# Key sums of the second self-attention: the probabilities of two key tiles added on VectorE ahead of the product with ones

## The chip, the cores and the metric

The kernel runs on one core of one Trainium2 chip. The metric is the device time of one execution in microseconds (us), the median of several runs. The core has TensorE (PE in the profile, with weight loads as PEld), VectorE (DVE), ScalarE (ACT), GpSimd (POOL) and SyncE (SP), each of which takes its instructions in the order in which the program hands them over, and waits at semaphores for the others.

## The reference, cut to what matters

The whole kernel is four layers of attention and feed-forward on x of shape 16 x 256 x 128 (batch, tokens, channels). The change is in the self-attention of layer 1 (16 heads of 32 channels), and in constants that are built at the start.

```python
x = _ln(xx, ln1_g, ln1_b)
# _mha(x, x, ..., causal=True):
xn = _ln(x, lnx_g, lnx_b)
yn = _ln(y, lny_g, lny_b)
q = jnp.einsum('bsc,hcd->bhsd', xn, wq)
k = jnp.einsum('btc,hcd->bhtd', yn, wk)
v = jnp.einsum('btc,hcd->bhtd', yn, wv)
a = jax.nn.softmax(jnp.einsum('bhsd,bhtd->bhst', q, k) * D ** (-0.5), axis=-1)
...
mask = (jnp.arange(t)[None, :] > jnp.arange(s)[:, None]).astype(a.dtype)
a = a * mask
o = jnp.einsum('bhst,bhtd->bhsd', a, v)
...
x_out = x + o @ li1_w + li1_b
```

The softmax runs over all 256 keys, and only then is the mask applied. So the denominator, the key sum, needs every probability of a query, while the weighted values need only the keys that come after the query.

## The kernel before, in words

`wide_self_attention` (from line 608, names `own_...` in the profile) walks over 16 batches. A batch n has four groups of four heads; a group's scores lie in PSUM as `SC` with keys on the partitions: four heads x (two key tiles x 256 queries). ScalarE takes their exponential into `prob[gr % 2]` (line 829, two halves), GpSimd writes the masked diagonal blocks into `kept` (`mask`, line 743), and TensorE's `weigh(n, gr, p)` makes of it one PSUM bank `O` (`own_heads`): columns 256 to 511 the key sums, columns 0 to 255 the weighted values, each head in a strip of 32 partitions.

In `weigh`, the key sums come first: for each of the two key tiles and each of the four heads a product of `ones_at` with 128 keys x 256 queries (line 948), eight in all, which wait only for the exponentials. Then comes the wait for the masks, and twelve products of V with 128 queries each (line 955). In fp32 each product stands as two MATMUL records in the trace. ScalarE copies the finished bank to `osb` (`heads`, line 834), which frees it.

The order of the work is written out by hand for each engine in its `body(n, p)`, and it overlaps neighbours: the body of batch n on TensorE makes the scores of n, the estimates of n + 1 (`piece`, line 914, a bf16 estimate of the scores from which VectorE takes maxima, line 672), the last group of n - 1, and the projections of n + 2. The places that the prediction speaks of:

- VectorE: `piece(n+1, 0)`, `piece(n+1, 1)`, `reciprocal(n-1)` (line 677, waits for GpSimd's `add_sums`, line 756), `piece(n+1, 2)`, the layer norm step `gather`, `normalise(n-1)` (lines 681 and 684), `piece(n+1, 3)`, the steps `centre` and `scale`, `piece(n+1, 4)`, `gather2`, `final(n-1)`, `piece(n+1, 5)`, `apply`, `piece(n+1, 6)`, `piece(n+1, 7)`.
- TensorE: ... `spread(n-1)` (line 966, waits for the reciprocal), `piece(n+1, 3)`, `transposed(n+2)` (line 887, which writes the bank that VectorE's `piece(n+1, 3)` must have read), `weigh(n, 0)`, `scores(n, 2)` (lines 932 and 937), `piece(n+1, 4)`, `out(n-1)`, `weigh(n, 1)`, ...
- ScalarE's `exponent(n, gr)` overwrites `prob[gr % 2]` once `weigh` of two groups earlier has finished.

At the start, `prepare` lets GpSimd build constants while SyncE issues the loads. One of them, `sel_head` (lines 2280 and 2304), is read by nothing.

The stage before this one of the same build, `narrow_self_attention` (lines 240 to 559, layer 0's self-attention, in the trace from about 24 to 480 us), is not touched, but the prediction reads TensorE's clock there.

Of the kernel before, what the change touches and what calls it, by code (L numbers as in the profile page):

```python
# [14 lines left out]
P = 128  # L15
# [3 lines left out]
H = 16  # L19
# [588 lines left out]
def wide_self_attention(nc, g, name, cfg):  # L608
# [13 lines left out]
    with ExitStack() as ctx:  # L622
        s = sem_space(nc, ctx, name, LN_SEMS + " f_full f_free m0_full m0_free m1_full m1_free h_full h_free scores_ready "
                      "exp_done masked low_ready recip_done heads_normed ones_ready bias_added summed")
# [10 lines left out]
        prob = [a(f"prob{i}", [P, 4, 512]) for i in range(2)]  # L635
        kept = [a(f"kept{i}", [P, 4, 2, P]) for i in range(2)]
# [17 lines left out]
        def _(dve):  # L654
# [19 lines left out]

            def reciprocal(n):
                dve.wait_ge(s.summed, 3 * (n + 1))
                dve.reciprocal(rec[:, :], total[:, :]).then_inc(s.recip_done, 1)
# [22 lines left out]
            def body(n, p):  # L700
                nx, last = has(n, 1), has(n, -1)
                gather, centre, scale, gather2, apply = (ln_steps(dve, s, g, cfg, n + 3, 1 - p) if has(n, 3)
                                                         else [lambda: None] * 5)
                if nx:
                    piece(n + 1, 0)
                    piece(n + 1, 1)
                if last:
                    reciprocal(n - 1)
                if nx:
                    piece(n + 1, 2)  # L710
                gather()
                if last:
                    normalise(n - 1)
                if nx:
                    piece(n + 1, 3)
                centre()
                scale()
                if nx:
                    piece(n + 1, 4)
                gather2()  # L720
                if last:
                    final(n - 1, 1 - p)
                if nx:
                    piece(n + 1, 5)
                apply()
                if nx:
                    piece(n + 1, 6)
                    piece(n + 1, 7)

# [149 lines left out]
        def _(pe):  # L879
# [62 lines left out]
            def weigh(n, gr, p):  # L942
                pr = prob[gr % 2]
                pe.wait_ge(s.exp_done, NEX * n + 2 * (gr + 1))
                wait(pe, s.h_free, h(f"w{gr}", n))
                for t in range(NT):
                    for i in range(4):
                        pe.matmul(O[STRIPS[i], T:2 * T], ones_at[:, gr, :], pr[:, i, t * T:(t + 1) * T],
                                  start=(t == 0), stop=False, skip_group_check=True)
                pe.wait_ge(s.masked, NEX * n + 2 * (gr + 1))  # L950
                if gr == 0:
                    pe.wait_ge(s.f_free, f("v1", n) + 1)
                for t, q, src in ((0, 0, kept[gr % 2][:, :, 0, :]), (1, 0, pr[:, :, T:T + P]), (1, 1, kept[gr % 2][:, :, 1, :])):
                    for i in range(4):
                        mm = pe.matmul(O[STRIPS[i], q * P:(q + 1) * P],
                                       V[p][:, t, gr * P + SLOT * i:gr * P + SLOT * (i + 1)], src[:, i, :],
                                       start=False, stop=(q == 1), skip_group_check=True)
                mm.then_inc(s.h_full, 1)
# [1300 lines left out]
def prepare(nc, g, w, dram):  # L2259

    with ExitStack() as ctx:
# [13 lines left out]
        def _(pool):  # L2275
# [4 lines left out]
            pool.memset(g.sel_head[:, :, :], 1.0)  # L2280
# [19 lines left out]
            for ident in (g.ident, g.identh):  # L2300
# [3 lines left out]
            keep(g.sel_head[:, :, :].rearrange("p (g j) k -> p g j k", g=G), ALU.is_equal, 0.0, 0,  # L2304
                 [[-HG, G], [-(SLOT + 1), HG], [0, P]], 1)
# [155 lines left out]
def build(nc, dram, cols, rows):  # L2461

    with ExitStack() as ctx:
# [22 lines left out]
        g.sel_head, g.sel_pair = sb("sel_head", [P, H, P], BF16), sb("sel_pair", [P, PAIRS, P], BF16)  # L2486
# [222 lines left out]
```

## Time and profile before

| what | us |
|---|---|
| median of three runs | 3108.93 (3107.56 to 3120.47) |
| the profiled execution | 3109.3 |
| its span, first to last instruction | 3107.6 |
| second self-attention, in the span | about 1040 to 1515 |
| the eight products with ones of all groups (line 948), time in which one runs | 69.0, 1024 records |
| the products with V (line 955), its two forms' times added | 78.1, 1536 records |
| TensorE busy over the whole span | 2417.4 (78%) |
| VectorE busy over the whole span | 1767.6 (57%) |

A busy time is the union of the instructions' intervals. Four products in four different strips run at the same time, so 16 records of 0.38 us take about 0.9 us and not 6. Idle time stands at the instruction that ended it, with the engine and line that it waited for. PEclk is the granted share of TensorE's full clock of 2.4 GHz; it has two levels, 1.0 and 0.5.

### The profile page before, as it was taken

Reading aid. Unit: us, or ns where it says so; the run is one execution under the profiler, and the core shown is the slowest. Engines: PE = TensorE matmul, PEld = TensorE weight load, DVE = VectorE, ACT = ScalarE, POOL = GpSimd, SP = SyncE. Lnnn points to the kernel's source line nnn. Section 1 sums busy time; section 2 is a strip of 40 time slices with the busy share of each in tenths; the row PEclk is TensorE's granted clock in tenths of the full one; section 3 lists DMA queues with packets and bytes.
Section 4 is the critical chain, followed back from the end, with each engine's and each line's share of the span. In section 5 each row is a group of like instructions: output and inputs, shape, how many; then the busy total and the mean of one; then the engine's idle time right before and its main releaser. Section 6 shows DMA issues by size and latency. Waiting matters only on the chain. (4 is left out here: it accounts for less than half of the span.)

```text
span 3107.6 us, 55503 instructions
## 1 busy us (share of the span) xinstructions
PE 2417.4 (78%) x18951; PEld 1695.0 (55%) x18990; DVE 1767.6 (57%) x4808; ACT 981.8 (32%) x1745; POOL 650.6 (21%) x1126
## 2 busy tenths in 40 slices
PE   3777777995999588888769888788971229999947
PEld 1333335774666255555557666676751127777732
DVE  3444445655444455565336665475659975555559
ACT  1222222332222255555433332403322223333321
POOL 3222221001000244443331111531102320000010
PEclk9888888985999699999979999998975559999969
DMA  3000000000000000000000000000000000000000
GB/s 104 1 0 0 0 1 1 0 0 1 0 0 0 24 2 0 0 0 1 1 10 1 0 0 1 1 27 1 0 1 0 0 0 1 0 0 0 1 0 27
DMA packets 12084, 16.10 MB, mean 5 GB/s; under 512 B 2641, under 2 KB 7953, under 8 KB 11857
## 3 DMA queue, kind: packets, MB, share of 16 engines
q1 hardware_dynamic: 11984, 14.81, 1.5%
q8 instruction: 59, 0.97, 0.1%
q14 instruction: 41, 0.33, 0.0%
HBM read 12.71 MB, written 2.10 MB: 5 GB/s over the span
## 5 line engine op out<-in xcount | busy, mean ns | idle before, releaser
L672 DVE TENSOR_REDUCE own_top<-own_estimate 128x2 bf16<-128x512 f32 x256 | 165.7, 692 | 181.7 <-PE own_estimate L914 179.4
L150 POOL TENSOR_SCALAR veps<-mv 128x2 f32<-128x2 f32 x160 | 35.6, 222 | 1043.8 <-DVE mv L185 1042.6
L1434 PE MATMUL second_bank<-second_qT,second_kT 128*128 128x256 f32 x768 | 234.6, 401 | 0.0
L1448 PEld LDWEIGHTS second_bank<-second_V,second_prob 128*128 128x128 f32 x1536 | 190.7, 191 | 36.9 <-ACT second_prob L1328 14.2
L1448 PE MATMUL second_bank<-second_V,second_prob 128*128 128x66 f32 (+2 forms) x1536 | 203.4, 272 | 3.0 <-DVE second_osb L1172 1.4
L1328 ACT ACTIVATE second_prob<-second_bank 128x512 f32<-128x512 f32 x192 | 114.6, 597 | 278.8 <-PE second_bank L1434 278.8
L308 DVE TENSOR_REDUCE own_top<-own_estimate 128x2 bf16<-128x512 f32 (+1 forms) x192 | 123.7, 686 | 116.8 <-PE own_estimate L489 114.5
L1156 DVE TENSOR_REDUCE second_negmax<-second_bank 128x8 f32<-128x512 f32 x192 | 127.5, 687 | 61.4 <-PE second_bank L1410 40.2
L152 POOL TENSOR_TENSOR rstd<-veps,minus_half 128x2 f32<-128x2 f32 x192 | 143.5, 748 | 16.1
L422 ACT ACTIVATE own_prob<-own_scores 128x1024 f32<-128x1024 f32 x96 | 93.0, 1021 | 162.9 <-PE own_scores L513 162.9
L1434 PEld LDWEIGHTS second_bank<-second_qT,second_kT 128*128 128x128 f32 x768 | 123.1, 202 | 30.2 <-issue 4.7
L2167 PE MATMUL second_bank<-identh,second_kh 128*128 128x128 bf16 x128 | 16.5, 310 | 155.2 <-ACT second_kh L2133 155.2
L829 ACT ACTIVATE own_prob<-own_scores 128x1024 f32<-128x1024 f32 x128 | 124.1, 1021 | 41.6 <-PE own_scores L937 41.6
L362 POOL TENSOR_SCALAR_AFFINE_SELECT own_prob<-own_prob 128x512 f32<-128x512 f32 (+1 forms) x96 | 74.2, 788 | 265.4 <-ACT own_prob L422 265.3
L743 POOL TENSOR_SCALAR_AFFINE_SELECT own_kept<-own_prob 128x512 f32<-128x512 f32 x128 | 78.2, 634 | 182.7 <-ACT own_prob L829 182.7
L1433 PE MATMUL second_bank<-second_negmaxT,sel_pair 128*128 128x256 bf16 x384 | 108.9, 284 | 1.7 <-ACT second_negmaxT L1301 0.9
L2167 PEld LDWEIGHTS second_bank<-identh,second_kh 128*128 128x128 bf16 x128 | 12.3, 141 | 169.0 <-ACT second_kh L2133 169.0
L1941 PE MATMUL first_bank<-weights_first,first_prob 128*128 128x128 f32 (+1 forms) x576 | 100.6, 297 | 0.0
L1924 PE MATMUL first_bank<-XA,weights_first 128*128 (+3 forms) x288 | 89.1, 391 | 2.4 <-PEq L122 2.4
L312 DVE RECIPROCAL own_rec<-own_heads 128x256 f32<-128x256 f32 x16 | 28.1, 1758 | 109.8 <-PE own_heads L529 109.8
L482 PE MATMUL own_estimate<-causal,identh 128*128 128x256 bf16 (+1 forms) x192 | 48.4, 336 | 51.3 <-DVE own_top L308 42.9
L1883 DVE TENSOR_TENSOR first_prob<-first_yT,first_bank 128x256 f32<-128x256 f32 x96 | 40.4, 421 | 82.8 <-ACT first_yT L1908 82.8
(395 smaller groups left out, 5931.2 us busy)
## 6 DMA issues: line engine op xcount, KB each, us to landing
out_x<-X SPq DMA_DIRECT2D x16, 128.0 KB, 1.8
row_tile<-in_rows SPq DMA_DIRECT2D x1, 1728.0 KB, 13.8
weights_first<-in_L_w SPq DMA_DIRECT2D x3, 512.0 KB, 5.4
weights_first<-in_L_w SPq DMA_DIRECT2D x2, 256.0 KB, 4.7
weights_second<-in_L_w SPq DMA_DIRECT2D x2, 256.0 KB, 2.8
A<-in_L_q SPq DMA_DIRECT2D x1, 512.0 KB, 4.5
A<-in_L_o SPq DMA_DIRECT2D x1, 512.0 KB, 6.4
XA<-in_L_w SPq DMA_DIRECT2D x1, 512.0 KB, 6.5
```

The source lines that it names most:

```text
L152: pool.tensor_tensor(out=buf.rstd[k][:, :], in0=buf.veps[k][:, :], in1=buf.minus_half[:, :], op=ALU.pow).then_inc(rstd, 1)
L308: dve.tensor_reduce(dst, src, AX_X, ALU.max, negate=True).then_inc(s.max_free, 1)
L422: act.activation(prob[r][:, 2 * half:2 * half + 2, :], SC[:, 2 * half:2 * half + 2, :], ACT.Exp, scale=cfg.scale).then_inc(s.exp_done, 1)
L672: dve.tensor_reduce(top[:, :, 2 * (i % 2) + b, i // 2], two_groups(MX[b]), AX_X, ALU.max, negate=True).then_inc(free, 1)
L829: act.activation(prob[gr % 2][:, 2 * half:2 * half + 2, :], SC[:, 2 * half:2 * half + 2, :], ACT.Exp, scale=cfg.scale).then_inc(s.exp_done, 1)
L1156: dve.tensor_reduce(g.negmax[:, qt, 8 * half:8 * half + 8], MX[i % 2][:, 0:512].rearrange("p (h k) -> p h k", h=8), AX_X, ALU.max, negate= ...
L1328: act.activation(g.prob[e % 3][:, :], SC[e % 2][:, :], ACT.Exp, scale=cfg.scale).then_inc(s.exp_done, 1)
L1433: pe.matmul(out, g.sel_pair[:, j, :], g.negmaxT[p][:, :], start=True, stop=False)
L1434: last = pe.matmul(out, g.kmask[p][:, j * P:(j + 1) * P], qT[p][:, j * NO // PAIRS, :], start=False, stop=True)
L1448: last = pe.matmul(O[qt][:, (j % PU) * w:(j % PU + 1) * w], g.prob[e % 3][:, i * T + qt * P:i * T + (qt + 1) * P], V[p][:, j, :, :].rearra ...
L1924: pe.matmul(HB[u % 3][0:r, 0:T], w1, x, start=True, stop=True)
L1941: last = pe.matmul(Y[p][:, t * P:(t + 1) * P], g.prob[u % 3][0:r, t * P:(t + 1) * P], w2, start=(u == 0 and t == 0), stop=(u == U - 1), sk ...
```

## The change

1. VectorE gets a step `add_tiles(n, gr)`: once the exponentials of a group are done it adds the two key tiles of `prob` into a new buffer `both[gr % 2]` (128 x 1024 fp32), four times per batch. Its places in VectorE's body are: behind the reciprocal, behind `scale`, behind `piece(n+1, 5)`, and at the end.
2. `weigh` waits for the masks first, makes the twelve products with V, then waits for the sum, and makes four products with ones instead of eight, at the end of the group's block.
3. `sel_head`, its memset and its selection are dropped.

```diff
+        both = [a(f"both{i}", [P, 4, T]) for i in range(2)]
...
+            def add_tiles(n, gr):
+                dve.wait_ge(s.exp_done, NEX * n + 2 * (gr + 1))
+                dve.tensor_tensor(out=both[gr % 2][:, :, :], in0=prob[gr % 2][:, :, 0:T], in1=prob[gr % 2][:, :, T:2 * T],
+                                  op=ALU.add).then_inc(s.added, 1)
...
                 if last:
                     reciprocal(n - 1)
+                add_tiles(n, 0)
                 if nx:
                     piece(n + 1, 2)
...
                 centre()
                 scale()
+                add_tiles(n, 1)
                 if nx:
                     piece(n + 1, 4)
...
                     piece(n + 1, 5)
+                add_tiles(n, 2)
                 apply()
                 if nx:
                     piece(n + 1, 6)
                     piece(n + 1, 7)
+                add_tiles(n, 3)
...
             def weigh(n, gr, p):
                 pr = prob[gr % 2]
-                pe.wait_ge(s.exp_done, NEX * n + 2 * (gr + 1))
+                pe.wait_ge(s.masked, NEX * n + 2 * (gr + 1))
                 wait(pe, s.h_free, h(f"w{gr}", n))
-                for t in range(NT):
-                    for i in range(4):
-                        pe.matmul(O[STRIPS[i], T:2 * T], ones_at[:, gr, :], pr[:, i, t * T:(t + 1) * T],
-                                  start=(t == 0), stop=False, skip_group_check=True)
-                pe.wait_ge(s.masked, NEX * n + 2 * (gr + 1))
                 if gr == 0:
                     pe.wait_ge(s.f_free, f("v1", n) + 1)
                 for t, q, src in ((0, 0, kept[gr % 2][:, :, 0, :]), (1, 0, pr[:, :, T:T + P]), (1, 1, kept[gr % 2][:, :, 1, :])):
                     for i in range(4):
-                        mm = pe.matmul(O[STRIPS[i], q * P:(q + 1) * P],
...
-                                       start=False, stop=(q == 1), skip_group_check=True)
+                        pe.matmul(O[STRIPS[i], q * P:(q + 1) * P],
...
+                                  start=(t == 0), stop=False, skip_group_check=True)
+                pe.wait_ge(s.added, G * n + gr + 1)
+                for i in range(4):
+                    mm = pe.matmul(O[STRIPS[i], T:2 * T], ones_at[:, gr, :], both[gr % 2][:, i, :],
+                                   start=False, stop=True, skip_group_check=True)
                 mm.then_inc(s.h_full, 1)
...
-            pool.memset(g.sel_head[:, :, :], 1.0)
...
-            keep(g.sel_head[:, :, :].rearrange("p (g j) k -> p g j k", g=G), ALU.is_equal, 0.0, 0,
-                 [[-HG, G], [-(SLOT + 1), HG], [0, P]], 1)
```

VectorE in the loop's body, from `piece(n+1, 1)` to `normalise(n-1)`, before (`own1_` are this stage's buffers, `estimate` the bank of a piece, `total` the key sums of n - 1):

```order
L672 TENSOR_REDUCE own1_top<-own1_estimate1 128x2
L676 ISA
L677 RECIPROCAL own1_rec<-own1_total 128x256
L671 REGISTER_ALU
L672 TENSOR_REDUCE own1_top<-own1_estimate0 128x2
```

and now (lines below `add_tiles` have moved by a few):

```order
L673 TENSOR_REDUCE own1_top<-own1_estimate1 128x2
L682 ISA
L683 RECIPROCAL own1_rec<-own1_total 128x256
L677 ISA
L678 TENSOR_TENSOR own1_both0<-own1_prob0 128x1024
L672 REGISTER_ALU
L673 TENSOR_REDUCE own1_top<-own1_estimate0 128x2
```

An addition of 1024 elements, with a wait of its own, now stands between the reciprocal and the maxima of `piece(n+1, 2)`, and so ahead of `normalise` and of `piece(n+1, 3)`.

TensorE in the loop's body, from `transposed(n+2)` to `scores(n, 2)`, before:

```order
L887 MATMUL own1_estimate0<-ident,xn1 128x128 x2
L60 REGISTER_ALU
L948 MATMUL own1_heads<-own1_prob0,own1_ones_at 32x256 x8
L952 ISA
L955 MATMUL own1_heads<-own1_kept0,own1_V1 32x128 x4
L955 MATMUL own1_heads<-own1_prob0,own1_V1 32x128 x4
L955 MATMUL own1_heads<-own1_kept0,own1_V1 32x128 x4
L60 REGISTER_ALU
L932 MATMUL own1_scores<-own1_shiftT1,own1_lane_sel 128x512 x4
```

and now:

```order
L897 MATMUL own1_estimate0<-ident,xn1 128x128 x2
L60 REGISTER_ALU
L957 ISA
L960 MATMUL own1_heads<-own1_kept0,own1_V1 32x128 x4
L960 MATMUL own1_heads<-own1_prob0,own1_V1 32x128 x4
L960 MATMUL own1_heads<-own1_kept0,own1_V1 32x128 x4
L963 ISA
L965 MATMUL own1_heads<-own1_both0,own1_ones_at 32x256 x4
L60 REGISTER_ALU
L942 MATMUL own1_scores<-own1_shiftT1,own1_lane_sel 128x512 x4
```

The eight products with ones have left the head of the block; four stand at its end, behind the wait for the sum (L963).

## Rows read from the trace of the kernel before

**Rows 1.** Timeline, TensorE: start us, us, engine line operation; first scores of two batches.

```profile
1095.82 0.39 PE L932 MATMUL own_scores<-own_shiftT,own_lane_sel 32*128 32x512 bf16 x4
...
1432.93 0.39 PE L932 MATMUL own_scores<-own_shiftT,own_lane_sel 32*128 32x512 bf16 x4
```

**Rows 2.** Busy time by stretch: us, busy (x) per engine, PEclk, DMA; the steady batches.

```profile
1100.00:1430.00 330.00, 290.52 (x3764) 185.82 (x3764) 195.19 (x404) 174.87 (x246) 140.46 (x236) 1.00 0.00 0
```

**Rows 3.** Timeline of one batch, TensorE from piece(n+1, 3) to scores(n, 2).

```profile
1217.73 0.39 PE L914 MATMUL own_estimate<-own_klow,own_qlow 32*128 32x256 bf16 x4
...
1219.50 0.44 PE L887 MATMUL own_estimate<-ident,xn 128*128 128x128 f32 x2 [1.38 <-DVE own_top L672]
...
1219.87 1.07 PE L948 MATMUL own_heads<-own_prob,own_ones_at 128*32 128x256 f32 x16
...
1220.75 0.40 PE L955 MATMUL own_heads<-own_kept,own_V 128*32 128x128 f32 x8
...
1221.52 0.39 PE L932 MATMUL own_scores<-own_shiftT,own_lane_sel 32*128 32x512 bf16 x4
```

**Rows 4.** Timeline of the same batch, VectorE and GpSimd around the reciprocal.

```profile
1212.73 1.29 DVE L672 TENSOR_REDUCE own_top<-own_estimate 128x2 bf16<-128x512 f32 x2 [1.74 <-PE own_estimate L914]
1212.85 0.72 POOL L756 TENSOR_TENSOR own_total<-own_total,own_osb 128x256 f32<-128x256 f32 x1
...
1213.93 1.74 DVE L677 RECIPROCAL own_rec<-own_total 128x256 f32<-128x256 f32 x1
...
1215.62 1.29 DVE L672 TENSOR_REDUCE own_top<-own_estimate 128x2 bf16<-128x512 f32 x2
...
1218.76 1.29 DVE L672 TENSOR_REDUCE own_top<-own_estimate 128x2 bf16<-128x512 f32 x2
```

**Rows 5.** Groups by line and form, VectorE: | busy us, mean ns | idle before.

```profile
L1141 DVE SCALAR_TENSOR_TENSOR first_kT<-first_bank,col_tile,head_mask 128x1024 f32<-128x1024 f32 x16 | 20.5, 1284 | 16.6 <-PE first_bank L1386 16.5
L1139 DVE TENSOR_TENSOR second_kT<-second_bank,head_mask 128x1024 f32<-128x1024 f32 x16 | 19.6, 1225 | 16.7 <-PE second_bank L1386 16.6
```

**Rows 6.** Timeline, VectorE at the places of the other three adds.

```profile
1209.69 1.30 DVE L672 TENSOR_REDUCE own_top<-own_estimate 128x2 bf16<-128x512 f32 x2 [2.98 <-PE own_estimate L914]
...
1223.03 1.29 DVE L672 TENSOR_REDUCE own_top<-own_estimate 128x2 bf16<-128x512 f32 x2 [1.75 <-PE own_estimate L914]
...
1229.38 0.60 DVE L191 TENSOR_SCALAR xn<-XA,mv,rstd 128x128 f32 x2 [1.10 <-POOL rstd L152]
```

**Rows 7.** Timeline, GpSimd: the masks of group 0 in the same batch.

```profile
1211.67 1.22 POOL L743 TENSOR_SCALAR_AFFINE_SELECT own_kept<-own_prob 128x512 f32<-128x512 f32 x2 [2.03 <-ACT own_prob L829]
```

**Rows 8.** Waits of TensorE between 60 and 460 us: waiter, waited for: total, times, longest.

```profile
PE own_front L469 <- DVE own_qm L297: 24.1, 14, 1.7
```

**Rows 9.** Busy time by stretch, narrow stage: PEclk is the third number from the end.

```profile
93.50:96.91 3.41, 3.41 (x40) 1.41 (x34) 1.29 (x2) 0.00 (x0) 2.04 (x4) 0.50 0.02 5
...
448.48:451.89 3.41, 3.41 (x40) 1.58 (x38) 1.29 (x2) 0.00 (x0) 1.18 (x2) 0.50 0.02 5
...
107.15:113.98 6.83, 5.01 (x34) 2.18 (x38) 1.21 (x2) 2.32 (x4) 0.40 (x1) 0.50 0.01 2
```

**Rows 10.** Timeline, TensorE: the 16 records of a group's scores, first and last batch.

```profile
1066.46 1.92 PE L937 MATMUL own_scores<-own_qT,own_kT 32*128 32x256 f32 x16
...
1487.17 1.03 PE L937 MATMUL own_scores<-own_qT,own_kT 32*128 32x256 f32 x16
```

**Rows 11.** Last batch: TensorE's wait for the reciprocal, and the clock around it.

```profile
1490.77 1.13 PE L966 MATMUL own_heads<-own_rec,own_spread_to 128*128 128x256 f32 x4 [2.57 <-DVE own_rec L677]
...
1488.20:1494.00 5.80, 3.22 (x37) 2.45 (x41) 3.14 (x3) 1.94 (x2) 2.64 (x5) 1.00 0.00 0
```

**Rows 12.** Timeline of the start: GpSimd's constants and SyncE's last load.

```profile
8.38 2.02 POOL L2295 TENSOR_SCALAR_AFFINE_SELECT sel_head<-sel_head 128x2048 bf16<-128x2048 bf16 x1
...
19.34 2.11 POOL L2321 TENSOR_TENSOR sel_expert<-sel_part 48x1024 bf16<-48x1024 bf16 x1
...
21.91 0.43 SPq L2270 DMA_DIRECT2D weights_second<-in_L_e  x1
```

More of the change, by code:

```diff
@@ L623, in wide_self_attention @@
         s = sem_space(nc, ctx, name, LN_SEMS + " f_full f_free m0_full m0_free m1_full m1_free h_full h_free scores_ready "
-                      "exp_done masked low_ready recip_done heads_normed ones_ready bias_added summed")
+                      "exp_done masked low_ready recip_done heads_normed ones_ready bias_added summed added")
         def a(what, shape, dt=F32):
@@ L954, in weigh @@
                     for i in range(4):
-                        mm = pe.matmul(O[STRIPS[i], q * P:(q + 1) * P],
-                                       V[p][:, t, gr * P + SLOT * i:gr * P + SLOT * (i + 1)], src[:, i, :],
-                                       start=False, stop=(q == 1), skip_group_check=True)
+                        pe.matmul(O[STRIPS[i], q * P:(q + 1) * P],
+                                  V[p][:, t, gr * P + SLOT * i:gr * P + SLOT * (i + 1)], src[:, i, :],
+                                  start=(t == 0), stop=False, skip_group_check=True)
[3 more added lines that the diff above has]
+                                   start=False, stop=True, skip_group_check=True)
                 mm.then_inc(s.h_full, 1)
@@ L2485, in build @@
         g.causal, g.ones = sb("causal", [P, P], BF16), sb("ones", [P, P])
-        g.sel_head, g.sel_pair = sb("sel_head", [P, H, P], BF16), sb("sel_pair", [P, PAIRS, P], BF16)
+        g.sel_pair = sb("sel_pair", [P, PAIRS, P], BF16)
         g.sel_expert = sb("sel_expert", [48, PAIRS, P], BF16)
```

## The prediction

> **What bounds the kernel now.** Only one stage changes, so I looked there alone: first at the rhythm of its batches, then at TensorE's share and clock, then at what ends TensorE's waits. Twelve batches follow each other in the same time: from 1095.82 to 1432.93 is 337.11, so 28.09 us a batch [rows 1]. Between 1100 and 1430 us TensorE is busy 290.5 of 330 us (88%) with the clock at its higher level throughout, VectorE 59%, the other two less [rows 2]. So TensorE bounds the stage, but not alone: once a batch it stands still for 1.38 us ahead of `transposed`, waiting for VectorE's first maximum of `piece(n+1, 3)` [rows 3]. Follow VectorE back from there: 1218.76, 1215.62, and the reciprocal from 1213.93 run one behind the other, with gather and normalise between and no idle time [rows 4]. At this place VectorE is the bound, and whatever is put into this chain moves `transposed`.
>
> **Part 1: half of the products with ones.** `weigh(n, 0)` runs from 1219.87 to the next block at 1221.52, 1.65 us; its eight products with ones take 0.88 us until the first product with V starts at 1220.75 [rows 3]. Four instead of eight save half, 0.44 us. Since the longer products now stand last, their tail may show behind the block: at most 1.07 - 0.88 = 0.19 us of it. I take 0.44, with 0.25 as the other end. Four such blocks a batch.
>
> **Part 2: the adds.** No row shows VectorE adding two tiles that both lie in SBUF. The nearest are two operations on 1024 fp32 elements with one tile from PSUM, 1.22 us and 1.28 us [rows 5]. I take 1.22, less 0.09 by which successive instructions overlap (1212.73 + 1.29 = 1214.02, and the next starts at 1213.93 [rows 4]): 1.13 us of the queue. Ends: 1.0 and 1.5.
>
> Three of the four find idle time in which they fit: 1.75 us ahead of `piece(n+1, 4)`, 1.10 us ahead of `apply`, 2.98 us ahead of the next batch's first piece [rows 6]. Add 2 is the tightest there, about 0.1 us over, and behind it only `piece(n+1, 6)` is late, whose bank TensorE wants a whole `weigh` later. Without that cover each would cost what add 0 costs.
>
> Add 0 has no cover. It stands in the chain above. The reciprocal itself can start earlier: `weigh(n-1, 3)` and hence `piece(n+1, 1)` come 0.44 us sooner, but GpSimd's total ends at 12.85 + 0.72 = 1213.57 and hangs on ScalarE, which does not move, so the gain there stops at 1213.61 instead of 1213.93: 0.32 us [rows 4]. `transposed` moves from 1219.50 by -0.32 + 1.13 = **+0.81 us**, to 1220.31. What stands behind it on TensorE is everything: `weigh(n, 0)` and the rest of the batch. Its wait grows too: `piece(n+1, 3)` needs the bank that VectorE frees at 1215.62 - 0.32 + 1.13 + 1.29 = 1217.72, so it starts about when it does now, and TensorE's idle time becomes 1.38 + 0.81 = 2.2 us.
>
> **Part 3: new waits.** The masks of group 0 end at 1212.89, `weigh(n, 0)` starts at 1219.87 [rows 3, 7]; the wait for masks at the head of the block costs nothing in the steady batches, and the sum of add 0 is there at about 1216.5. In the last batch, where nothing overlaps, the last group loses the 0.4 us for which its ones ran beside the masks.
>
> **Part 4: sel_head.** GpSimd's constants end at 19.34 + 2.11 = 21.45 us, SyncE issues its last load until 21.91 + 0.43 = 22.34 [rows 12]. SyncE is later, so 2.02 us of selection and the memset ahead of it go from beside it: 0, and at most 0.9 us if SyncE's end were not the later one in effect.
>
> **Sum at an unchanged clock.** Per steady batch +0.81 (add 0) - 3 x 0.44 (groups 0, 1, 2 behind it; the gain of group 3 is the 0.32 already counted) = -0.51. Twelve batches: -6.1. The other four batches (first, last three) have 16 blocks, 7.0 us at 0.44, of which the add and the last group's masks take something back; I take -3, ends -7 and 0. Against the profiled execution's 3109.3 that is 3100.
>
> **Part 5: the clock.** A longer wait of TensorE can lower its clock. In the narrow self-attention TensorE waits 14 times for 1.7 us ahead of line 469 [rows 8], and behind each of these waits the granted clock is 0.50 (1.2 GHz) for 3.41 us; the first and the last of the 14 stretches are shown [rows 9]. In our stage the wait of 1.38 us was followed by no fall in twelve batches [rows 2]. 2.2 us lies above 1.7. Against it: one wait of 2.57 us in the last batch, after which the clock stayed at 1.00 [rows 11]. With 14 of 15 waits above 1.7 us followed by a fall, I take ten falls in the twelve batches.
>
> Price of a fall: what TensorE does at the lower level takes 1.92 us against 1.03 [rows 10], so a stretch of 3.41 us does the work of 3.41 x 1.03 / 1.92 = 1.83 us and loses 1.58. TensorE is busy 88% there, so 1.4; behind `transposed` the blocks are dense, so I take 1.5. Ten falls: +15. 3100 + 15 = **3115**, and the median of before is 0.4 below its profiled execution, which changes nothing. The stage then gains on the products, gives two thirds back at add 0, and more than the rest at the clock.
>
> **Rivals.**
> - *The clock holds.* For it: the twelve waits of 1.38 and the one of 2.57 us at full clock in this very stage. Against it: the 14 of 14 in the narrow stage. Time 3100. The Trainium skill (TensorE: Matmul & The Clock Gate, section Why this matters for your kernels) warns of idle gaps between bursts of matmuls that are longer than the 2.2 us here, and by that rule this rival would be the outcome. The trace does not agree with it: falls stand behind waits of 1.7 us.
> - *Slower: the low stretch is twice as long.* In the narrow stage another kind of stretch lasts 6.83 us, with TensorE busy 5.01 of it [rows 9]. Its place would be `transposed` to `weigh(n, 1)`. Price: 5.01 x (1 - 1.03 / 1.92) = 2.3 to 2.9, say 2.6 a batch; 12 x (2.6 - 0.51) - 3 = +22, time 3131. It decides once TensorE waits again inside the first low stretch. Against it: from `weigh(n, 0)` on TensorE has work for several us without a wait.
> - *The add is cheaper than any row of its length*, 0.6 us: add 0 then costs 0.2, a batch -1.1, the wait is 1.6 us and the clock may hold: 3109.3 - 13 - 3 = 3093.
> - *The change does not do what it says*: the block shrinks by 0.2 us instead of 0.44, because loading weights or the tail sets its length. A batch then costs +0.2 ahead of the clock, with ten falls 3109.3 + 2.5 + 15 - 1 = 3126.
>
> **How the numbers follow.** Forecast 3115 with chance 0.58; clock holds 0.17; twice as long 0.13; cheap add 0.06; block shrinks little 0.06. The forecast alone spans 3107 (six falls) to 3124 (twelve falls, add at 1.5). The range of 8 in 10 leaves out the cheap add and most of the long stretches: 3097 to 3128. A measurement of this kernel can tell about 0.5%, 15.5 us: faster means under 3093.4, slower over 3124.5. Slower: most of the long stretches, half of the last rival and a tail of the forecast, 0.19. Faster: half of the cheap add and a little of the holding clock, 0.05. The rest, 0.76, is no change.
>
> **What would show it.** The timeline of a steady batch: four products with ones in about 0.43 us at the end of each block; the add at 1.2 us directly behind the reciprocal; the wait ahead of `transposed` at 2.2 us. The busy table by stretch: PEclk in 1100 to 1430 us at about 0.9 instead of 1.00. The distance of the first scores of two batches: 27.6 us where the clock holds, about 29 where it falls. If batches take 27.6 us all through, Part 5 was wrong; if they take 27 us or less, add 0 had cover that I did not see; if more than 30, the low stretches are long.

## The result, and the profile after

The median of 20 runs of the changed kernel is 3121.87 us (3111.93 to 3124.06), that of 20 runs of the kernel before beside them 3113.53 us (3107.56 to 3120.47). The ratio is 1.0023, 95% interval 1.0014 to 1.0032: 4 to 10 us slower, less than the 0.5% that the prediction takes as the least change to be told. The profiled execution took 3114.84 us, with a span of 3112.9 us; all rows of after below are from it. It is a short one: three of the 20 runs lie below 3115 us, the other 17 between 3119 and 3124.

The answer to [rows 1], timeline of TensorE (start us, us, engine line operation), the first scores of the same two batches:

```profile
1090.99 0.40 PE L942 MATMUL own_scores<-own_shiftT,own_lane_sel 32*128 32x512 bf16 x4
...
1436.49 0.40 PE L942 MATMUL own_scores<-own_shiftT,own_lane_sel 32*128 32x512 bf16 x4
```

345.50 us for twelve batches instead of 337.11. They are no longer alike: six take 27.95 to 28.07 us (mean 28.01), six 29.37 to 29.69 (mean 29.57). The answer to [rows 2], busy time by stretch (us, then PE, PEld, DVE, ACT, POOL, then PEclk): the steady batches, one of six short stretches in them, and two long ones at the last batch:

```profile
1100.00:1430.00 330.00, 274.15 (x3312) 172.62 (x3310) 247.82 (x442) 169.99 (x240) 152.76 (x229) 0.97 0.00 0
1133.26:1136.67 3.41, 3.41 (x42) 2.00 (x32) 1.93 (x4) 1.13 (x3) 0.00 (x0) 0.50 0.00 0
1484.84:1491.66 6.82, 6.02 (x66) 3.81 (x70) 1.30 (x2) 2.92 (x4) 1.21 (x3) 0.50 0.01 2
1508.73:1518.97 10.24, 6.14 (x40) 3.88 (x40) 2.87 (x3) 0.60 (x1) 1.63 (x3) 0.50 0.00 0
```

TensorE works 16 us less in this window, VectorE is up from 59% to 75%, and the clock is at 0.50 for 3.41 us in each of the six long batches (a fall, from here on). What ended TensorE's waits there (waiter, waited for: total, times, longest), against 16.6 us, 12 times, 1.4 of the same wait before:

```profile
PE own_estimate L897 <- DVE own_top L673: 24.5, 12, 2.0
...
PE own_estimate L924 <- DVE own_top L673: 8.8, 23, 0.5
```

The second line is new; before, the profile counts no such wait in this window. It holds two waits a batch: one of 0.30 us ahead of `piece(n+1, 3)`, and one of 0.46 that is shown below.

The answer to [rows 3, 4], timeline of a batch without a fall, VectorE and TensorE:

```profile
1240.95 1.75 DVE L683 RECIPROCAL own_rec<-own_total 128x256 f32<-128x256 f32 x1
...
1242.62 1.16 DVE L678 TENSOR_TENSOR own_both<-own_prob 128x1024 f32<-128x1024 f32 x1
...
1243.70 1.28 DVE L673 TENSOR_REDUCE own_top<-own_estimate 128x2 bf16<-128x512 f32 x2
...
1247.56 0.44 PE L897 MATMUL own_estimate<-ident,xn 128*128 128x128 f32 x2 [2.04 <-DVE own_top L673]
...
1247.93 0.43 PE L960 MATMUL own_heads<-own_kept,own_V 128*32 128x128 f32 x8
...
1248.61 0.61 PE L965 MATMUL own_heads<-own_both,own_ones_at 128*32 128x256 f32 x8
...
1249.16 0.40 PE L942 MATMUL own_scores<-own_shiftT,own_lane_sel 32*128 32x512 bf16 x4
```

The block of `weigh` lasts 1249.16 - 1247.93 = 1.23 us instead of 1.65. The add stands 1.08 us in the queue, and `transposed` waits 2.04 us instead of 1.38. So far this is the picture of the forecast. The same batch around add 2, with GpSimd, is not:

```profile
1255.40 1.21 DVE L678 TENSOR_TENSOR own_both<-own_prob 128x1024 f32<-128x1024 f32 x1
1255.45 1.24 POOL L150 TENSOR_SCALAR veps<-mv 128x2 f32<-128x2 f32 x1
...
1256.78 0.72 POOL L152 TENSOR_TENSOR rstd<-veps,minus_half 128x2 f32<-128x2 f32 x1
1257.46 1.22 POOL L753 TENSOR_SCALAR_AFFINE_SELECT own_kept<-own_prob 128x512 f32<-128x512 f32 x2
1257.60 1.16 DVE L191 TENSOR_SCALAR xn<-XA,mv,rstd 128x128 f32 x2 [0.99 <-POOL rstd L152]
...
1258.94 1.30 DVE L673 TENSOR_REDUCE own_top<-own_estimate 128x2 bf16<-128x512 f32 x2 [0.17 <-DVE xn L191]
...
1260.38 0.39 PE L924 MATMUL own_estimate<-own_klow,own_qlow 32*128 32x256 bf16 x4 [0.46 <-DVE own_top L673]
```

GpSimd's two-element operation `veps` (L150) takes 1.24 us, as in all twelve of these batches, where before it took 0.22 in each, and ends 0.08 us after the add. `rstd` comes later by that, `apply` (L191) therefore starts beside the masks and takes 1.16 us instead of the 0.60 of [rows 6], and TensorE waits 0.46 us for a bank that used to be free.

The last batch is also new. Before, timeline of GpSimd and TensorE at the last group:

```profile
1502.64 1.22 POOL L743 TENSOR_SCALAR_AFFINE_SELECT own_kept<-own_prob 128x512 f32<-128x512 f32 x2 [1.77 <-ACT own_prob L829]
1503.14 1.07 PE L948 MATMUL own_heads<-own_prob,own_ones_at 128*32 128x256 f32 x16 [0.96 <-ACT own_osb L834]
...
1504.00 0.43 PE L955 MATMUL own_heads<-own_kept,own_V 128*32 128x128 f32 x8
...
1504.44 0.43 PE L955 MATMUL own_heads<-own_kept,own_V 128*32 128x128 f32 x8
...
1508.22 1.13 PE L966 MATMUL own_heads<-own_rec,own_spread_to 128*128 128x256 f32 x4 [3.36 <-DVE own_rec L677]
...
1517.45 0.66 PE L1654 MATMUL second_bank<-ident,xn 128*128 128x128 f32 x2 [4.34 <-DVE xn L191]
```

And after, with VectorE's add; L1663 is the next stage's first product, as L1654 above:

```profile
1506.64 1.23 DVE L678 TENSOR_TENSOR own_both<-own_prob 128x1024 f32<-128x1024 f32 x1 [2.59 <-ACT own_prob L839]
1506.74 2.21 POOL L753 TENSOR_SCALAR_AFFINE_SELECT own_kept<-own_prob 128x512 f32<-128x512 f32 x2 [1.50 <-ACT own_prob L839]
...
1509.01 0.65 PE L960 MATMUL own_heads<-own_kept,own_V 128*32 128x128 f32 x8 [3.11 <-POOL own_kept L753]
...
1510.28 1.08 PE L965 MATMUL own_heads<-own_both,own_ones_at 128*32 128x256 f32 x8
...
1525.74 0.62 PE L1663 MATMUL second_bank<-ident,xn 128*128 128x128 f32 x2 [4.33 <-DVE xn L191]
```

The masks take 2.21 instead of 1.22 us beside the add, TensorE waits 3.11 us for them, and the clock is at 0.50 for some 20 us from just ahead of this batch on, in three stretches, two of them shown above; before, it stayed at 1.00 until 1516.86. From the first scores of the last batch to the next stage: 1525.74 - 1486.01 = 39.73 us, against 1517.45 - 1483.65 = 33.80. Of these 5.93 us more, 1.36 come ahead of the last group. The last group, from the end of the block before it (its start less the wait ahead of it) to its own end, takes 1511.36 - 1505.90 = 5.46 us instead of 1504.87 - 1502.18 = 2.69, so 2.77 more. From there to the next stage it is 14.38 instead of 12.58, so 1.80 more, with the same waits as before and a lower clock.

**Where the time went**, in the profiled executions: the twelve batches +8.4 (six falls of 1.56, less 12 x 0.08), the first and the two ahead of the last -1.3, the last +5.9; the stage +13.0 in all (451.4 to 464.4). The whole execution shows only +5.5, because the untouched stages ahead and behind came out 7.4 us shorter. They scatter by as much: in the executions shown here this stage begins anywhere between 1057.65 and 1068.56 us. The median difference of 8.3 us lies between the two.

### The profile page after: what moved, and what is told of

It reads as the page before. It is cut to its first block and busy times, and to the rows that moved or that the text cites. A ratio compares the mean times of both kernels' runs of the same rounds, so it can differ in the third digit from the quotient of the medians.

```text
span 3112.9 us, 54667 instructions
## 1 busy us (share of the span) xinstructions
PE 2403.6 (77%) x18478; PEld 1681.7 (54%) x18478; DVE 1845.7 (59%) x4872; ACT 981.1 (32%) x1745; POOL 668.6 (21%) x1124
## 5 line engine op out<-in xcount | busy, mean ns | idle before, releaser
L150 POOL TENSOR_SCALAR veps<-mv 128x2 f32<-128x2 f32 x160 | 48.6, 304 | 1044.8 <-DVE mv L185 1043.7
L2176 PE MATMUL second_bank<-identh,second_kh 128*128 128x128 bf16 x128 | 16.6, 311 | 155.4 <-ACT second_kh L2142 155.4
```

## The experiments

Each edit is made to the changed kernel or, where it says so, to the kernel before or to another kernel of this section. "Steady" is the distance of batches 1 to 12, by the first scores; "stage" goes from the first scores of batch 0 to the next stage's first product. Both are from one profiled execution. The ratio compares all runs of a kernel with runs of before beside them; these medians of before lie between 3111.5 and 3118.8 us, so only ratios are compared from kernel to kernel. `half_ones` and `memset2` leave keys out of the key sums and are there for their times alone.

| kernel | ratio, 95% interval | steady, without fall / with | falls in 12 | last batch | stage |
|---|---|---|---|---|---|
| before | 1 | 28.09 / - | 0 | 33.8 | 451.4 |
| after | 1.0023 (1.0014 to 1.0032) | 28.01 / 29.57 | 6 | 39.7 | 464.4 |
| half_ones | 0.9928 (0.9913 to 0.9942) | 26.38 / - | 0 | 37.8 | 430.9 |
| adds_only | 1.0113 (1.0097 to 1.0128) | 29.23 / 30.72 to 30.86 | 11 | 37.5 | 489.2 |
| fill | 1.0002 (0.9993 to 1.0011) | 28.02 / - | 0 | 39.7 | 454.0 |
| add0_late | 0.9996 (0.9988 to 1.0005) | 27.62 / 29.18 | 2 | 39.3 | 454.4 |
| delay | 1.0077 (1.0063 to 1.0091) | 29.07 / 30.70 | 11 | 33.8 | 484.1 |
| add2_late | 1.0006 (0.9995 to 1.0016) | 27.85 / 29.43 | 4 | 36.0 | 455.8 |
| memset2 | 1.0008 (0.9999 to 1.0018) | 27.46 / 28.99 | 7 | 40.2 | 458.7 |
| moved | 0.9974 (0.9963 to 0.9986) | 27.45 / 29.05 | 1 | 38.2 | 450.7 |
| regathered | 0.9979 (0.9970 to 0.9989) | 27.18 / - | 0 | 41.6 | 450.2 |
| moved_fill | 0.9984 (0.9975 to 0.9993) | 27.45 / - | 0 | 41.1 | 453.6 |
| moved_end | 0.9958 (0.9943 to 0.9972) | 27.45 / - | 0 | 38.0 | 447.3 |
| sel_only | 0.9991 (0.9982 to 1.0000) | 28.09 / - | 0 | 36.1 | 453.8 |

### The two halves of the change, each alone

**half_ones** has no adds; the four products read the first key tile instead of the sum.

```diff
-                add_tiles(n, 0)
...
-                pe.wait_ge(s.added, G * n + gr + 1)
...
-                    mm = pe.matmul(O[STRIPS[i], T:2 * T], ones_at[:, gr, :], both[gr % 2][:, i, :],
+                    mm = pe.matmul(O[STRIPS[i], T:2 * T], ones_at[:, gr, :], pr[:, i, 0:T],
```

> The change without its adds: VectorE does nothing new, the four products with ones at the end of each block read the first key tile alone (the second key tile is left out of the key sums). My theory: each block is 0.43 us shorter, the reciprocal can start 0.32 us earlier, so a batch takes 28.09 - 0.32 - 3 x 0.44 = 26.5 us, 12 x 1.6 + 6 = 25 us less in all, ratio to the kernel before 0.992, clock at 1.00. Rival (the block does not shrink by half of its ones, because loading weights or the tail sets its length): batches at 27.3 us or more, ratio 0.996 or above.

Its steady batches and a stretch of the last batch, busy time by stretch as above, and the last batch with the last group's wait for the masks:

```profile
1100.00:1430.00 330.00, 288.60 (x3624) 183.78 (x3624) 206.68 (x422) 185.47 (x261) 147.73 (x248) 1.00 0.00 0
1483.19:1493.43 10.24, 7.54 (x24) 6.02 (x24) 3.12 (x4) 0.00 (x0) 0.00 (x0) 0.50 0.00 0
```

```profile
1459.71 0.61 PE L938 MATMUL own_scores<-own_shiftT,own_lane_sel 32*128 32x512 bf16 x4 [0.48 <-ACT own_shiftT L826]
...
1478.85 1.22 POOL L749 TENSOR_SCALAR_AFFINE_SELECT own_kept<-own_prob 128x512 f32<-128x512 f32 x2 [1.76 <-ACT own_prob L835]
1480.13 0.43 PE L956 MATMUL own_heads<-own_kept,own_V 128*32 128x128 f32 x8 [2.17 <-POOL own_kept L749]
...
1480.81 0.61 PE L960 MATMUL own_heads<-own_prob,own_ones_at 128*32 128x256 f32 x8
...
1497.53 0.66 PE L1658 MATMUL second_bank<-ident,xn 128*128 128x128 f32 x2 [4.33 <-DVE xn L191]
```

A batch saves 1.71 us, four blocks of some 0.43: the products' share is as forecast, and the clock holds there. But the last batch takes 37.8 us, 4.0 more than before, without any add. The new order of the block is the small part of that: V's first product of the last group starts 2.17 us behind the block before it, where before it was 0.96 of waiting and 0.86 of products with ones, 1.82 in all. The large part is the clock, at 0.50 for the 10.24 us shown: from the end of the last block to the next stage it takes 16.1 us instead of 12.6. This is one execution: a fall in the last batch comes with the old code too, as in `sel_only` (36.1 us). The masks take 1.22 us here and 2.21 in after, which is the difference of the two waits (2.17 and 3.11): the part of the wait in after that comes from the add.

**adds_only** has the adds at their places and the eight products with ones where they were; the sums are not used, but TensorE waits for them behind the masks.

```diff
                 pe.wait_ge(s.masked, NEX * n + 2 * (gr + 1))
+                pe.wait_ge(s.added, G * n + gr + 1)
                 if gr == 0:
```

> The four adds at their places, but the block as before: eight products with ones first, then V; TensorE also waits for the sum, which nothing reads. My theory: transposed moves by 1.13 us a batch and the wait ahead of it to about 2.4 us; the clock falls behind most of these waits, 1.5 us each: batches of 29.2 us without and 30.7 us with a fall, ratio 1.005 to 1.010. Rival (adds are covered by VectorE's idle time, the cost of the change lies in the new order of the block): batches near 28.1 us, ratio 1.000 to 1.002.

One batch shows the adds' price without a fall, 29.23 - 28.09 = 1.14 us; from the next on the clock falls in every batch. TensorE in that batch, at `piece(n+1, 3)` and `transposed`:

```profile
1108.49 0.39 PE L924 MATMUL own_estimate<-own_klow,own_qlow 32*128 32x256 bf16 x4 [0.30 <-DVE own_top L673]
1110.93 0.44 PE L897 MATMUL own_estimate<-ident,xn 128*128 128x128 f32 x2 [2.05 <-DVE own_top L673]
```

Add 0 makes nearly all of it: `transposed` starts 12.35 us behind the first scores instead of 11.31, by a new wait of 0.30 and one that is 0.67 longer. Add 2 makes the other 0.1. It stops `veps` here too (1.24 us), but behind blocks that are as long as before TensorE hardly notices.

### Is it the wait that lowers the clock?

**fill** puts three products into a free score bank into the wait. It does more work than after.

```diff
+            def fill(n):
+                pe.wait_ge(s.exp_done, NEX * n + 4)
+                for _ in range(3):
+                    pe.matmul(SC[:, 0, 0:T], cfg.wk[:, 0:P], xkv[:, :], start=True, stop=True, skip_group_check=True)
...
                 if nx2:
+                    fill(n)
                     transposed(n + 2, p)
```

> The changed kernel with three more products of 256 columns (1.3 us of TensorE) between piece(n+1, 3) and transposed(n+2), into the score bank that is free there, read by nothing: TensorE's wait of 2.05 us is partly filled. My theory (the clock falls because of that wait): no stretch at 0.50 between 1100 and 1430 us, all twelve batches at about 28.0 us, ratio to the kernel before 0.998 to 1.000. Rival (the low stretches come of something else, or the longer batches are not the clock's): low stretches and batches of 29.6 us remain, ratio 1.002 or more.

Busy time by stretch and what is left of the wait:

```profile
1100.00:1430.00 330.00, 291.10 (x3501) 185.50 (x3504) 252.38 (x446) 176.84 (x250) 158.86 (x236) 1.00 0.00 0
```

```profile
PE own_estimate L897 <- DVE own_top L673: 6.1, 11, 0.6
```

No fall from 1069 to 1472 us, every steady batch 27.97 to 28.07. The shorter waits (L924) are left as they were; with the one long wait filled, the batches of 29.6 are gone.

**delay** is the kernel before with a memset of 1024 unused elements on VectorE at add 0's place, 0.91 us; the products are untouched.

```diff
                     reciprocal(n - 1)
+                dve.memset(idle[:, :], 0.0)
                 if nx:
                     piece(n + 1, 2)
```

> The kernel before the change, with nothing of the change but a delay: VectorE fills an unused tile of 1024 elements (about 0.9 us) between the reciprocal and piece(n+1, 2). My theory: transposed moves by 0.85 us a batch, its wait grows from 1.38 to about 2.2 us, and the clock falls behind it though the products are those of before: batches of 28.9 us without and 30.4 with a fall, ratio 1.004 to 1.009. Rival (a longer wait alone does not lower the clock, the fewer products with ones of the change are needed for it): clock at 1.00, batches at 28.9 us, ratio 1.003.

Timeline at `transposed` (L889 here) in one of its batches, and the clock behind it:

```profile
1232.48 0.44 PE L889 MATMUL own_estimate<-ident,xn 128*128 128x128 f32 x2 [2.04 <-DVE own_top L673]
```

```profile
1233.44:1236.85 3.41, 3.41 (x52) 2.42 (x44) 0.71 (x3) 1.13 (x3) 0.00 (x0) 0.50 0.00 0
```

The delay alone does it, in the old kernel: 29.07 us once, then 30.70 with a fall in every batch, 1.63 more. With `fill` this shows the cause in the steady batches from both sides. The length of a wait is not the whole condition: a wait of 2.04 is followed by a fall in all batches but one here and in half of them in after, and in the last batch of before the clock held behind waits of 2.57 [rows 11] and 3.36 us. Why isn't settled.

### What keeps the batches without a fall at 28.0 instead of 27.6?

**add0_late** moves add 0 behind `piece(n+1, 3)`, ahead of `centre`.

```diff
-                add_tiles(n, 0)
...
                     piece(n + 1, 3)
+                add_tiles(n, 0)
                 centre()
```

> The changed kernel with the first add alone moved, from behind the reciprocal to behind piece(n+1, 3). My theory: transposed starts 0.32 us earlier than before the change, its wait is at most 1.4 us, no fall of the clock; the ones of weigh(n, 0) wait about 0.6 us for the add; add 2 still costs 0.4: a batch 28.09 - 0.32 - 1.32 + 0.6 + 0.4 = 27.5 us, ratio 0.996. Rival (the place of the first add does not matter, VectorE's load of 75% does): batches and ratio as in the changed kernel, 28.0 to 29.6 us and 1.002.

The wait ahead of `transposed` is back at 1.3 to 1.4 us, that of 0.30 ahead of `piece(n+1, 3)` is gone, and a batch takes 27.62. Only 0.4 us come back, as TensorE now waits 0.5 us for the sum. Twice in twelve batches the clock still falls, which it never did in those of before; but here a second wait follows the first, as in one of the two:

```profile
1240.39 0.44 PE L897 MATMUL own_estimate<-ident,xn 128*128 128x128 f32 x2 [1.37 <-DVE own_top L673]
...
1242.12 0.72 PE L965 MATMUL own_heads<-own_both,own_ones_at 128*32 128x256 f32 x8 [0.49 <-DVE own_both L678]
```

That fall begins at 1242.54. Whether it takes both waits was not tested.

**add2_late** moves add 2 behind `apply`.

```diff
-                add_tiles(n, 2)
                 apply()
+                add_tiles(n, 2)
```

> The changed kernel with the third add alone moved, from ahead of apply to behind it. In the changed kernel's trace GpSimd's veps of that moment takes 1.24 us instead of 0.22 while the add runs, apply comes about 1 us later, and TensorE waits 0.5 us ahead of piece(n+1, 7). My theory: that wait goes, a batch without a fall of the clock takes 27.6 us instead of 28.0; the wait of 2.05 us ahead of transposed and the falls behind it stay, so batches of 29.1 us remain among them; 0.4 x 12 = 5 us less than the changed kernel, ratio to the kernel before about 1.001. Rival (the missing 0.4 us a batch lies elsewhere, in the block's order or its tail): batches of 28.0 us and 1.002 as in the changed kernel.

27.85, less than half of the expected gain. `veps` is back at 0.22 us and `apply` at 0.60, but now the add itself meets the masks of group 3:

```profile
1198.38 2.21 POOL L753 TENSOR_SCALAR_AFFINE_SELECT own_kept<-own_prob 128x512 f32<-128x512 f32 x2 [0.67 <-ACT own_prob L839]
1198.60 1.49 DVE L678 TENSOR_TENSOR own_both<-own_prob 128x1024 f32<-128x1024 f32 x1 [0.18 <-DVE xn L191]
```

**memset2** tells the collision from the time in VectorE's queue.

```diff
+                if gr == 2:
+                    dve.memset(both[0][:, :, :], 0.0).then_inc(s.added, 1)
+                    return
                 dve.tensor_tensor(out=both[gr % 2][:, :, :], in0=prob[gr % 2][:, :, 0:T], in1=prob[gr % 2][:, :, T:2 * T],
...
-                    mm = pe.matmul(O[STRIPS[i], T:2 * T], ones_at[:, gr, :], both[gr % 2][:, i, :],
+                    mm = pe.matmul(O[STRIPS[i], T:2 * T], ones_at[:, gr, :], pr[:, i, 0:T] if gr == 2 else both[gr % 2][:, i, :],
```

> Add 2 alone is replaced by a VectorE memset of the same 1024 elements into the same buffer, 0.91 us instead of 1.16, which reads nothing; the products with ones of group 2 read the first key tile alone, so the second key tile is left out of that group's key sums. Theory (what add 2 costs is that GpSimd's small operation beside it takes 1.24 instead of 0.22 us, so that rstd and apply come late): the small operation takes 0.22 us again and a batch without a fall of the clock takes 27.6 us instead of 28.0, falls as in the changed kernel; ratio 1.000 to before. Rival (it is the 1.2 us in VectorE's queue): the memset takes off 0.25 us of them, a batch without a fall takes 27.8 to 28.0 us; ratio 1.001 to 1.002.

The place of add 2 in its timeline:

```profile
1201.33 0.22 POOL L150 TENSOR_SCALAR veps<-mv 128x2 f32<-128x2 f32 x1
1201.52 0.91 DVE L679 MEMSET own_both<- 128x1024 f32 x1 [0.16 <-issue]
1201.64 0.72 POOL L152 TENSOR_TENSOR rstd<-veps,minus_half 128x2 f32<-128x2 f32 x1
1202.46 0.60 DVE L191 TENSOR_SCALAR xn<-XA,mv,rstd 128x128 f32 x2
```

27.46 without a fall: 0.55 us less for an instruction that is only 0.3 shorter, and less than the rival's 27.8. The collision with GpSimd is the price of add 2 in after; in `adds_only` the same collision cost 0.1, so the price depends on how early TensorE is there. Adds 1 and 3 are still in this kernel and cost next to nothing: 26.38 of `half_ones` and 1.04 for add 0 from `adds_only` give 27.42 without them (an estimate, as the blocks of `adds_only` are the old ones).

### Better places for the adds

**moved** puts add 0 behind `piece(n+1, 3)`, add 1 behind `piece(n+1, 4)` and add 2 behind `apply`.

```diff
-                add_tiles(n, 0)
...
                     piece(n + 1, 3)
+                add_tiles(n, 0)
                 centre()
                 scale()
-                add_tiles(n, 1)
                 if nx:
                     piece(n + 1, 4)
+                add_tiles(n, 1)
...
-                add_tiles(n, 2)
                 apply()
+                add_tiles(n, 2)
```

> The changed kernel with three adds moved: the first behind piece(n+1, 3), the second behind piece(n+1, 4), the third behind apply. My theory: the two costs of the adds are gone but for a wait of weigh(n, 0) of about 0.6 us for the first add: batches at 27.2 us with few falls of the clock, ratio 0.995. Rival (VectorE's load sets the pace wherever the adds stand): batches at 27.6 us or more, ratio 0.998 or more.

**regathered** is `moved` with `gather` moved behind add 0 as well, add 1 behind `centre` and `scale` behind `piece(n+1, 4)`.

```diff
-                gather()
                 if last:
                     normalise(n - 1)
                 if nx:
                     piece(n + 1, 3)
                 add_tiles(n, 0)
+                gather()
                 centre()
-                scale()
+                add_tiles(n, 1)
                 if nx:
                     piece(n + 1, 4)
-                add_tiles(n, 1)
+                scale()
                 gather2()
```

> As moved, and the layer norm's gather moved too, from ahead of normalise to behind the first add, scale behind piece(n+1, 4) and the second add behind centre: 0.75 us less stand ahead of piece(n+1, 3). My theory: transposed starts 0.75 us earlier, its wait shrinks to about 0.6 us, no fall of the clock: batches at 26.6 us, ratio 0.993, faster than either kernel. Rival (another chain, through ScalarE's exponentials or the first add, then ends last): batches stay at 27 us or more, ratio 0.995 or above.

`moved`, with batches of 27.45 us between theory and rival, is the first kernel with the whole computation whose interval lies clear below 1; its 0.26% are less than the 0.5% of a change. `regathered` came out as its rival said. It has shorter batches and no falls there, but does not gain by it: TensorE still waits 1.1 us ahead of `transposed` and 0.5 for the sum, and at the end batch 14 takes 25.80 us instead of the 22.95 of before, and the last batch 41.6.

**moved_fill** is `moved` with two filling products in the wait (`range(2)` in `fill`), which add work.

```diff
                 if nx2:
+                    fill(n)
                     transposed(n + 2, p)
```

> The kernel with add 0 behind piece 3, add 1 behind piece 4 and add 2 behind apply (batches of 27.45 us, falls behind some of its waits of 1.4 us), and two more 256-column products into a free score bank in the wait ahead of transposed. Theory (the wait lowers the clock, the adds cost nothing at these places): no fall between 1100 and 1430 us, every batch 27.45 us, 12 x 0.64 = 8 us less than before plus the last batches, ratio 0.995 to 0.997. Rival (falls were already rare there, and the extra products delay transposed): batches of 27.5 to 27.8 us, ratio 0.998 to 1.000.

No fall in the steady batches, 329.4 us for twelve of them, 7.7 less than before; but the whole gains no more than `moved` did, and the stage is 2.9 us longer. The loss is at the end: the last batch takes 41.1 us (38.2 in `moved`) and batch 14 takes 25.80 (24.21). In batch 14 there is no `transposed`, TensorE waits for the sum, and the clock falls:

```profile
1456.59 0.85 PE L965 MATMUL own_heads<-own_both,own_ones_at 128*32 128x256 f32 x8 [1.99 <-DVE own_both L678]
```

**moved_end** puts add 0 of the last two batches back behind the reciprocal.

```diff
                     reciprocal(n - 1)
+                if not has(n, 2):
+                    add_tiles(n, 0)
...
-                add_tiles(n, 0)
+                if has(n, 2):
+                    add_tiles(n, 0)
```

> The moved_fill kernel, with add 0 of the last two batches (which have no transposed behind piece 3) back behind the reciprocal. Theory (the gain of 7.6 us in the steady batches was lost in the last ones, where TensorE waited 1.99 us for the sum of group 0 and its clock fell): batch 14 takes about 23 us instead of 25.8 and its wait for the sum is gone, steady batches stay at 27.45 us; ratio 0.9975, below 0.998. Rival (the loss lies in the falls behind other waits at the end, which the kernel before has too): batch 14 above 24.5 us, ratio 0.998 to 0.999.

Batch 14 takes 22.67 us and this wait is gone; the steady batches:

```profile
1100.00:1430.00 330.00, 293.21 (x3513) 183.28 (x3506) 254.61 (x457) 179.44 (x254) 164.94 (x240) 1.00 0.00 0
```

3102.81 against 3118.77 us, ratio 0.9958: clear below before and after, though by less than the 0.5% of a change. Its stage is 4.1 us shorter than that of before in the profiled executions; the interval of the ratio says 9 to 18 us. What makes up the rest was not traced; the profiled execution of before, 3109.3 us, lies 9.5 below the median that this ratio is taken against. What is left in it is the last batch, where the masks still end a wait of 3.11 us.

### The constant

**sel_only** is the kernel before without `sel_head`.

```diff
-            pool.memset(g.sel_head[:, :, :], 1.0)
...
-            keep(g.sel_head[:, :, :].rearrange("p (g j) k -> p g j k", g=G), ALU.is_equal, 0.0, 0,
```

> The kernel before with sel_head, its memset and its selection dropped, nothing else. Theory (SyncE's last load ends the start of the kernel): the first layer starts when it did, ratio 1.000 (0.9995 to 1.0005). Rival (GpSimd's constants end it): 2 us less, ratio 0.9994, and the second self-attention starts 2 us earlier.

GpSimd's last constant, SyncE's last load and VectorE's first operation:

```profile
15.54 2.11 POOL L2318 TENSOR_TENSOR sel_expert<-sel_part 48x1024 bf16<-48x1024 bf16 x1
...
21.89 0.43 SPq L2270 DMA_DIRECT2D weights_second<-in_L_e  x1
23.59 1.12 DVE L279 MEMSET own_V<- 128x1280 f32 x1 [23.59 <-PEq L122]
```

GpSimd ends 3.8 us earlier than in [rows 12], the load and the start of the first layer 0.02: these rows decide for the theory. The ratio, 0.9991 (0.9982 to 1.0000), can't, since it holds the 0.9994 of the rival as well as 1; the last batch of this stage alone, the same code as before, took 2.3 us longer than there, with the clock at 0.50 for 10 us of it.

## Why the prediction was right

The time, the sign and the mechanism in the steady batches were right: most of the gain on the products is given back at add 0, and the clock decides. The sum came out near the measurement with three terms that were off: add 2, the last batch and the number of falls.

- **Part 1** (block 0.44 shorter): right. 0.42 in the timeline, 0.43 by `half_ones`.
- **Part 2, add 0** (1.13 us of the queue, `transposed` +0.81, wait 2.2): right in kind, a little too large. The add stands 1.08 in the queue, the wait grew by 0.66 to 2.04, and `transposed` starts 0.62 later behind its batch's first scores than before (11.93 us, in the batch shown, against 11.31). `piece(n+1, 3)` starts about when it did, as forecast: the block ahead is shorter, and TensorE waits 0.30 there.
- **Part 2, the other adds**: here a step failed, "Three of the four find idle time in which they fit". Adds 1 and 3 do. Add 2 fits into VectorE's idle time too, but that time was a wait for GpSimd, and the add stops an operation of the very chain that is waited for. It costs 0.55 us a batch (28.01 against 27.46 in `memset2`). The rule of the Trainium skill that the last section names speaks against this place; the prediction did not weigh it.
- **Part 3** (the wait for masks costs nothing in the steady batches, 0.4 us in the last): right for the steady batches, and for what the order alone costs in the last: 2.17 - 1.82 = 0.35 us by `half_ones`. What it left out there is the collision (the masks take 0.99 us longer beside the add, and the wait for them is 3.11) and the clock: Part 5 counts falls in the twelve batches alone, and the stretches of 6.82, 3.41 and 10.24 us at the last batch stand in no term. That batch lost 5.9 us, and the four outer ones together lost 4.6, where they were to gain 3. Its length scatters by some 2 us between executions of one code (33.8 in before, 36.1 in `sel_only`); the changed kernel and three that differ from it little (`fill`, `add0_late`, `memset2`) have 39.3 to 40.2. Which wait lowers the clock in the last batch was not tested.
- **Part 4** (0): right, by the rows of `sel_only`.
- **Sum at an unchanged clock** (-0.51 a batch): -0.08. Without the collision it would have been 27.46 - 28.09 = -0.63.
- **Part 5** (ten falls at 1.5 us): the mechanism is shown by `fill` and `delay`. A fall costs 1.56 (1.63 in `delay`). The profiled execution has six falls, the lower end of the forecast's own range. Its runs' median is 7 us above it. That these runs had more low stretches is on record: over the whole span the granted clock is 0.873 to 0.875 in the three short runs and 0.869 to 0.872 in the other 17. In which stage they fell is not. The count of 14 falls behind 15 waits left out the 3.36 us in the last batch of before, behind which the clock held. And the "about 0.9" for PEclk does not follow from ten falls, which make 1 - 10 x 3.41 x 0.5 / 330 = 0.95; six make the 0.97 of the row.

In figures: forecast -6.1 - 3 + 15 = +6; measured in the stage -1.0 + 4.6 + 9.4 = +13, of which the scatter of other stages hid 7.4 in the profiled execution. The first two terms came out 5.1 and 7.6 too low, the falls 5.6 too high. That 3115 was met so closely there is luck; the measured difference of 4 to 10 us holds the forecast's +6.

Of the rivals, the holding clock was worked out at 3100, 9 us below before; `fill`, where the clock holds in the steady batches, came out level with before (1.0002), since add 2 and the last batch remain. The rule of the Trainium skill cited beside it, taken as saying that shorter gaps are harmless, is not borne out: waits of 2.04 us were followed by falls, six times in after and in every steady batch of `delay` but one. The other three did not come about: the low stretches of the steady batches last 3.41 us, the add takes 1.16 to 1.23, and the block shrank by 0.42.

## What to carry to other kernels

Ahead of moving work into an engine's idle time, look at what ends that time: if it is a wait for an engine with which the work collides, the idle time is no cover. A wait of TensorE that grows by some tenths can cost more through its clock than by itself, so price the wait and the stretch behind it together, and test it with a filler and with a delay. Look at the last batch apart: where nothing overlaps, a collision and a fall of the clock cost there what they do not cost in the loop.

## What the runs showed of the hardware that was not expected

An addition on VectorE with two tiles from SBUF and an operation on GpSimd that reads SBUF stop each other. `veps` took 1.24 instead of 0.22 us beside add 2, a pair of masks 2.21 instead of 1.22 in the last batch, and the add 1.49 instead of 1.16 where the masks had started first; beside a memset `veps` kept its 0.22. The Trainium skill says of this (SBUF — State Buffer, section SBUF: two separate sides) that the two engines share a pair of ports, and that whichever instruction starts first keeps it to its end, a VectorE instruction with two SBUF inputs against a GpSimd instruction that reads SBUF among them. The trace agrees: `veps` ends 0.08 us behind the add, and the pair of masks is longer by 0.99, nearly the add that it started beside.

The clock of TensorE fell behind a wait of 1.3 to 1.4 us that another of 0.49 follows (twice in twelve batches of `add0_late`, once in `moved`); behind the 1.38 us of before alone it never did in twelve batches, nor behind 1.1 and 0.5 in those of `regathered`. And once a fall has come in every batch (`delay`, `adds_only`), the batches settle at one length with it, 30.70 us eleven times in `delay` and 30.72 in `adds_only`.
